# Two cross-attention layers on one core: turning the softmax probabilities by DMA, in a schedule written out step by step

## The chip, the cores and the metric

The kernel runs on one core of a Trainium2 chip. The metric is the device time of one execution in microseconds (us). Lower is better. The time before is the median of three runs.

## What is computed

The input x is (4, 2048, 512) in fp32, the context (4, 77, 512). Layer 0 normalises x and the context (with a scale and a shift per column), projects queries, keys and values, and attends with 16 heads of 32 columns over the 77 context rows. Its result is added to x. Layer 1 takes that sum as its query and the raw context as keys and values, adds biases, projects the heads' result by `W_o`, adds the query back and normalises the rows. Cut to what matters:

```
# layer 0
xn = layernorm(x, gamma_x, beta_x); fn = layernorm(xf, gamma_f, beta_f)
q, k, v = xn @ Wq, fn @ Wk, fn @ Wv
w = softmax(einsum('bthd,bnhd->btnh', q, k) * scale, axis=2)
x = x + einsum('btnh,bnhd->bthd', w, v)
# layer 1
Q, K, V = x @ Wq.T + bq, ctx @ Wk.T + bk, ctx @ Wv.T + bv
attn = softmax(Q K^T / sqrt(D_K), axis=-1)
x = (attn V) @ W_o.T + b_o + x
out = (x - mean) / sqrt(var + LN_EPS) * ln_gamma + ln_beta
```

## The kernel before

The 8192 rows of x are cut into 16 blocks of 512 rows, each of 4 tiles of 128 rows. A **unit** is one tile, 8 of the 16 heads and one layer, so a block has 8 units per layer and the program 256. A **round** `m` works on layer 0 of block `m` and on layer 1 of block `m - 1`: 16 steps, one unit each. Names that end in a pair (HI, LO) hold a number as two halves, the rounded value and the rest; a product of two such pairs is three matmuls (high by high, high by low, low by high).

A unit goes through these lines. `make_scores` (L725) multiplies queries by keys, 6 matmuls of 308 columns, into the tile `scores` of PSUM (the matmul results' memory). `find_top` (L1109) takes each head's maximum on DVE, `subtract_top` (L1117) subtracts it into `prob` in SBUF, `exponent` (L902) exponentiates on ACT. `turn_prob` (L735) turns the 128x640 fp32 probabilities by 5 transposes of TensorE into `turned` in PSUM. `prob_high` (L907, ACT) and `prob_low` (L1124, DVE) split that into two fp16 halves, each in two instructions. `weigh_values` (L753) multiplies by the values and by a column of ones, 15 matmuls of 66 or 99 columns, into `heads_out`. `invert` (L1132) and `norm_heads` (L1146) divide on DVE.

Between units lie the **items** of a plan, 24 per round: `zT`, `xT`, `cT` (L691) turn a tile by 4 transposes, `qa`, `qb` (L597) project queries of layer 0 and 1, `wo` (L705) projects the heads' result, each by 12 matmuls of 512 columns with fp32r operands. ACT's `take_high` (L864, L866) and DVE's `take_low` (L1080, L1086, L1089) split or take each result. Row statistics run on DVE (L1032, L1094), the reciprocal roots in four small POOL instructions (L475 to L481); `add_x` (L518), `bias_x1` (L530) and `finish` (L539, L541) are POOL's wide ones. `renew_kv` (L894, L897) copies a block's keys and values on ACT, five instructions per block and layer. SP issues all DMAs: `load`, `keep` (x kept a second time by a copy in SBUF, L424) and `store`; before the first unit it places the values with 12 issues per layer (L394).

The order on each engine is written out by hand: the plan is a dictionary from step to items, and per step PE does the transposes of this unit, the values of the last one, the scores of the next but one, and the items:

```python
                        if now:
                            turn_prob(*now)
                        if last:
                            weigh_values(*last)
                        ...
                        if after_next:
                            make_scores(*after_next, a_item_before(m, layer, u))
```

Rounds 2 to 13 are a hardware loop (`pe.Fori(2, STEADY)`), the others are written out.

Of the kernel before, what the change touches and what calls it, by code (L numbers as in the profile page):

```python
# [7 lines left out]
F32R = mybir.dt.float32r  # L25
# [5 lines left out]
P = 128  # L31
HI, LO = 0, 1
X0, X1 = 0, 1


class Order:

    def __init__(self, in_round, where, first):
        self.in_round, self.where, self.first = in_round, where, first

    def done(self, kind, t, b):

        m = b + self.where[kind, t]
        if isinstance(m, int):
            return sum(len(self.in_round(i)) for i in range(self.first, m)) + self.in_round(m).index((kind, t)) + 1
        n = len(self.in_round(2))
        before = sum(len(self.in_round(i)) for i in range(self.first, 2))  # L50
        return m * n + (before - 2 * n + self.in_round(2).index((kind, t)) + 1)

    def before(self, kind, t, b):

        n = self.done(kind, t, b) - 1
        return None if isinstance(n, int) and n == 0 else n


def build(nc, x, ctx_in, ctxT_in, wq0, wk0, wv0, gx, bx, gf, bf, w1T, bq1, bk1, bv1, woT, bo, lng, lnb, out):
# [17 lines left out]
    SCALE = 1.0 / float(np.sqrt(np.float32(HD)))  # L77
    BC = B * C
# [11 lines left out]
    def is_int(n, top):  # L90

        return isinstance(n, int) and n <= top
# [3 lines left out]

    plan = {(0, 0): ("cT2", "wo1"), (0, 1): ("xT3", "wo2"), (0, 2): ("cT3", "qb0"), (0, 3): (None, "wo3"),
# [3 lines left out]

    plan_0 = {(0, 2): (None, "zT0"), (0, 3): (None, "zT1"), (0, 4): (None, "zT2"), (0, 5): (None, "zT3"),
              (0, 6): (None, "qa0"), (0, 7): (None, "qa1"), (1, 0): (None, "qa2"), (1, 1): (None, "qa3"),
              (1, 2): ("xT0", "xT1"), (1, 3): ("xT2", None)}
# [5 lines left out]
    def plan_of(m):  # L120
        return {0: plan_0, BLOCKS: plan_16, BLOCKS + 1: plan_17}.get(m, plan) if isinstance(m, int) else plan
# [6 lines left out]
    def exists(b):  # L128

        return not isinstance(b, int) or 0 <= b < BLOCKS  # L130
# [1130 lines left out]
```

## Time and profile before

| | |
|---|---|
| median of 3 runs | 1289.88 us (1289.14 to 1291.12) |
| span of the profiled execution, first to last instruction | 1289.3 us |
| mean granted TensorE clock | 0.985 |
| PE busy | 1191.2 us, 92% |
| DVE busy | 1083.5 us, 84% |
| ACT busy | 788.4 us, 61% |
| POOL busy | 481.4 us, 37% |

The profiled execution's span is 0.6 us under the median. A matmul's busy time overlaps the next one's, so that 92% is an upper figure for PE. The distance from one group's start to the next is what a group costs in a full queue.

### The profile page before, as it was taken

Reading aid. Unit: us, or ns where it says so; the run is one execution under the profiler, and the core shown is the slowest. Engines: PE = TensorE matmul, PEld = TensorE weight load, DVE = VectorE, ACT = ScalarE, POOL = GpSimd, SP = SyncE. Lnnn points to the kernel's source line nnn. Section 1 sums busy time; section 2 is a strip of 40 time slices with the busy share of each in tenths; the row PEclk is TensorE's granted clock in tenths of the full one; section 3 lists DMA queues with packets and bytes.
Section 4 is the critical chain, followed back from the end, with each engine's and each line's share of the span. In section 5 each row is a group of like instructions: output and inputs, shape, how many; then the busy total and the mean of one; then the engine's idle time right before and its main releaser. Section 6 shows DMA issues by size and latency. Waiting matters only on the chain.

```text
span 1289.3 us, 29725 instructions
## 1 busy us (share of the span) xinstructions
PE 1191.2 (92%) x9968; PEld 983.4 (76%) x9968; DVE 1083.5 (84%) x2371; ACT 788.4 (61%) x1407; POOL 481.4 (37%) x783
## 2 busy tenths in 40 slices
PE   5877899999999999999999999999999999999796
PEld 4656688787787878788787888788787878788674
DVE  5757888888888888888888888888888888888875
ACT  3345665757566666667566666766666666665542
POOL 5202313525262433526252433525252342515242
PEclk9979999999999999999999999999999999999998
DMA  6343010202011020202011020202011020100001
GB/s 211 70 92 125 22 53 18 83 9 81 16 50 39 24 73 16 81 8 73 24 41 49 24 73 8 89 8 73 16 41 56 16 81 9 59 9 26 9 17 42
DMA packets 53620, 61.88 MB, mean 48 GB/s; under 512 B 24085, under 2 KB 24597, under 8 KB 53577
## 3 DMA queue, kind: packets, MB, share of 16 engines
q1 hardware_dynamic: 53577, 61.31, 15.0%
q8 instruction: 27, 0.44, 0.1%
q14 instruction: 16, 0.13, 0.0%
HBM read 26.44 MB, written 16.78 MB: 34 GB/s over the span
## 4 chain that ended last, share of the span: by engine, by line
PE 68%; DVE 17%; issue 7%; ACT 3%; SPq 2%; DMA 2%; DVEq 0%; POOL 0%; POOLq 0%; ACTq 0%
PE misc L597 27%; PE misc L705 14%; PE scores L725 10%; PE turned L735 7%; PE heads_out L753 6%; DVE xT L1089 4%; DVE probT L1124 3%; DVE top L1109 3%; PE scores L691 3%; SPq L394 2%; DVE prob L1117 2%; ACT q_all L864 1%; DVE x L1146 1%; DMA xin<-xnew 1%; DVE rden L1132 1%
## 5 line engine op out<-in xcount | busy, mean ns | idle before, releaser
L597 PE MATMUL misc<-xT,w_q 128*128 128x512 f32 x1476 | 388.9, 408 | 11.3 <-DVE xT L1089 9.9
L597 PEld LDWEIGHTS misc<-xT,w_q 128*128 128x128 f32 x1476 | 268.7, 189 | 72.7 <-DVE xT L1089 14.7
L725 PE MATMUL scores<-k_now,q_all 128*128 128x308 f16 x1536 | 246.2, 297 | 23.5 <-DVE xT L1089 17.3
L907 ACT ACTIVATE probT<-turned 128x384 f16<-128x384 f32 (+1 forms) x512 | 194.3, 434 | 119.0 <-PE turned L735 118.6
L1124 DVE TENSOR_TENSOR probT<-turned,probT 128x384 f16<-128x384 f32 (+1 forms) x512 | 235.9, 461 | 4.1 <-ACT probT L907 4.0
L902 ACT ACTIVATE prob<-prob 128x616 f32<-128x616 f32 x256 | 184.9, 722 | 51.5 <-DVE prob L1117 51.0
L1117 DVE TENSOR_TENSOR prob<-scores,top 128x616 f32<-128x616 f32 x256 | 203.4, 795 | 12.4
L735 PE MATMUL turned<-ident,prob 128*128 128x128 f32 x1280 | 185.1, 276 | 25.0 <-DVE probT L1124 21.2
L705 PE MATMUL misc<-w_o,cT 128*128 128x512 f32 x756 | 201.8, 410 | 0.1
L1109 DVE TENSOR_REDUCE top<-scores 128x8 f32<-128x616 f32 x256 | 199.8, 781 | 1.2 <-PE scores L725 1.1
L735 PEld LDWEIGHTS turned<-ident,prob 128*128 128x128 f32 x1280 | 151.8, 141 | 60.3 <-DVE probT L1124 17.1
L753 PE MATMUL heads_out<-v_now,probT 128*128 128x66 f16 (+1 forms) x3840 | 184.5, 200 | 3.5 <-DVE zc L1146 2.7
L725 PEld LDWEIGHTS scores<-k_now,q_all 128*128 128x128 f16 x1536 | 132.7, 98 | 70.6 <-DVE xT L1089 20.3
L753 PEld LDWEIGHTS heads_out<-v_now,probT 128*128 128x128 f16 x3840 | 176.5, 98 | 8.5 <-DVE zc L1146 3.8
L864 ACT ACTIVATE q_all<-misc,cols 128x512 f16<-128x512 f32 x123 | 84.6, 688 | 155.9 <-PE misc L597 155.9
L530 POOL TENSOR_TENSOR x1b<-x,rows_bc 128x512 f32<-128x512 f32 x64 | 82.2, 1286 | 216.9 <-DVE zc L1080 216.9
L705 PEld LDWEIGHTS misc<-w_o,cT 128*128 128x128 f32 x756 | 137.4, 190 | 28.2 <-DVE cT L1089 0.5
L475 POOL TENSOR_TENSOR rstd<-mv,eps 128x1 f32<-128x1 f32 (+1 forms) x129 | 25.4, 197 | 353.9 <-DVE mv L1037 262.9
L1086 DVE SCALAR_TENSOR_TENSOR q_all<-misc,cols,q_all 128x512 f16<-128x512 f32 x123 | 92.3, 751 | 69.2 <-ACT q_all L864 65.4
L518 POOL TENSOR_TENSOR x<-x,xin 128x512 f32<-128x512 f32 x64 | 82.1, 1283 | 125.0 <-DVE x L1146 125.0
L539 POOL TENSOR_TENSOR zc<-zc,rows_bc 128x512 f32<-128x512 f32 x61 | 77.7, 1274 | 69.3 <-ACT zc L873 69.3
L866 ACT ACTIVATE cT<-scores 128x512 fp32r<-128x512 f32 x63 | 37.7, 598 | 94.1 <-PE scores L691 94.0
(117 smaller groups left out, 1402.8 us busy)
## 6 DMA issues: line engine op xcount, KB each, us to landing
xnew<-x SPq DMA_DIRECT2D x64, 256.0 KB, 2.7
xin<-xnew SPq DMA_DIRECT2D x64, 256.0 KB, 2.7
result<-zc SPq DMA_DIRECT2D x64, 256.0 KB, 2.0
x1b<-w_turned SPq DMA_DIRECT2D x2, 1024.0 KB, 8.6
x<-w_turned SPq DMA_DIRECT2D x1, 1024.0 KB, 6.7
x<-wk SPq DMA_DIRECT2D x1, 1024.0 KB, 8.2
x1b<-wv SPq DMA_DIRECT2D x1, 1024.0 KB, 5.3
x<-wq SPq DMA_DIRECT2D x1, 1024.0 KB, 5.4
```

The lines of the kernel that those rows point to most:

```text
L597: mm = pe.matmul(dst, w[a][:, k, g * P:(g + 1) * P], act[b][:, k, :], start=(n == 0), stop=(n == 3 * KC - 1))
L705: mm = pe.matmul(bank, cT[i][:, k, t * P:(t + 1) * P], w_o[j][:, k, :], start=(n == 0), stop=(n == 3 * KC - 1))
L725: mm = pe.matmul(scores[:, half, g, 0:GK], q[i][:, 2 * half + g, t * P:(t + 1) * P], k_now[layer][:, j, 2 * half + g, :], start=(r == 0), ...
L735: mm = pe.transpose(turned[:, c // 3, c % 3 * P:(c % 3 + 1) * P], prob[u % 2][:, c * P:(c + 1) * P], ident[:])
L753: mm = pe.matmul(y[:, h0 * VW:h1 * VW], pt[i][u % 2][:, c * P:(c + 1) * P], vnow(layer, j, half, s, h1 - h0), start=(c == 0 and i == HI an ...
L864: act.activation(dst, src, ACT.Identity, bias=cols[:, bias_col[kind], t:t + 1]).then_inc(s_high, 1)
L902: act.activation(p, p, ACT.Exp).then_inc(s_exp, 1)
L907: act.activation(probT[HI][u % 2][:, a:z], turned[:, part, 0:z - a], ACT.Copy).then_inc(s_phigh, 1)
L1086: dve.scalar_tensor_tensor(dst, src, cols[:, bias_col[kind], t:t + 1], high, ALU.add, ALU.subtract).then_inc(s_low, 1)
L1109: dve.tensor_reduce(mx, s, AX.X, ALU.max).then_inc(s_top, 1)
L1117: dve.tensor_tensor(prob[u % 2][:, 0:UK].rearrange("p (g h c) -> p g h c", g=2, c=C), s, mx.unsqueeze(3).to_broadcast([P, 2, GH, C]), ALU. ...
L1124: dve.tensor_tensor(probT[LO][u % 2][:, a:z], turned[:, part, 0:z - a], probT[HI][u % 2][:, a:z], ALU.subtract).then_inc(s_plow, 1)
```

## The change

It takes the transposes of the probabilities from TensorE. In SBUF, ACT now writes the fp16 high half (`prob_high`, L733), and POOL the low half (`prob_low`, L435), both into `halves` (128 x 2 x 640, fp16). SP then issues one transposing DMA per unit (`turn_prob`, L331) from `halves` into `probT`. The values are weighed two steps after the unit's own (before: one). `turned` is gone, and its PSUM banks go to `misc`, which has three. All items go through `misc` in turn.

Operands of all projections are fp16 pairs in place of fp32r pairs; weights are scaled by 8, and what reads the result divides by 8. The bias `bo` goes into the values' bias of layer 0 (and out of the queries' bias), so `bias_x1` goes. x is loaded into two buffers and not copied in SBUF, so `keep` goes. Keys and values are renewed once per batch (4 blocks). The plan has new steps, the first and last rounds are 8 steps shorter each, and no hardware loop is left: every round is written out. Layer 1 of block 0 follows its layer 0 without steps that have no unit.

In TensorE's queue, a step of round 2 before (`turned` and `scores` are PSUM tiles, `misc` is an item's result):

```order
L735 MATMUL turned<-ident,prob 128x128 x5
L753 MATMUL heads_out<-v_now,probT 128x66 x3
L753 MATMUL heads_out<-v_now,probT 128x99 x3
L753 MATMUL heads_out<-v_now,probT 128x66 x3
L753 MATMUL heads_out<-v_now,probT 128x99 x3
L753 MATMUL heads_out<-v_now,probT 128x66 x3
L725 MATMUL scores<-k_now,q_all 128x308 x6
L705 MATMUL misc<-w_o,cT 128x512 x12
L735 MATMUL turned<-ident,prob 128x128 x5
```

and a step with two transposing items now:

```order
L576 MATMUL scores<-k_now,q_all 128x308 x6
L589 MATMUL heads_out<-v_now,probT 128x66 x3
L589 MATMUL heads_out<-v_now,probT 128x99 x3
L589 MATMUL heads_out<-v_now,probT 128x66 x3
L589 MATMUL heads_out<-v_now,probT 128x99 x3
L589 MATMUL heads_out<-v_now,probT 128x66 x3
L538 MATMUL misc<-ident,zn 128x128 x8
L576 MATMUL scores<-k_now,q_all 128x308 x6
```

The 5 transposes are gone, scores come first, and transposing items stand in pairs.

In SP's queue, a late round before:

```order
L432 DMA result<-zc 128x512
L424 DMA xin<-xnew 128x512
L432 DMA result<-zc 128x512 x2
L424 DMA xin<-xnew 128x512
L432 DMA result<-zc 128x512
L424 DMA xin<-xnew 128x512 x2
```

and a round now:

```order
L331 DMA_TRANSPOSE probT<-halves 128x10x128 x7
L337 DMA result<-zc 128x512
L331 DMA_TRANSPOSE probT<-halves 128x10x128 x2
L337 DMA result<-zc 128x512
L331 DMA_TRANSPOSE probT<-halves 128x10x128
L323 DMA xin<-x 128x512
L331 DMA_TRANSPOSE probT<-halves 128x10x128
L337 DMA result<-zc 128x512
L331 DMA_TRANSPOSE probT<-halves 128x10x128
L323 DMA xin<-x 128x512
```

Loads and stores now stand behind transposes in the same queue, and each transpose is issued only when its unit's low half is made.

In POOL's queue, a stretch of a middle round before:

```order
L518 TENSOR_TENSOR x<-x,xin 128x512
L475 TENSOR_TENSOR rstd<-mv,eps 128x1
L477 TENSOR_TENSOR rstd<-rstd,minus_half 128x1
L479 TENSOR_TENSOR shift<-mv,rstd 128x1
L481 TENSOR_TENSOR shift<-zero,shift 128x1
L539 TENSOR_TENSOR zc<-zc,rows_bc 128x512
L541 TENSOR_TENSOR zc<-zc,rows_bc 128x512
```

and three steps now:

```order
L428 TENSOR_TENSOR zc<-zc,rows_bc 128x512
L430 TENSOR_TENSOR zc<-zc,rows_bc 128x512
L435 TENSOR_TENSOR halves<-prob,halves 128x616
L382 TENSOR_TENSOR rstd<-mv,eps 128x1
L384 TENSOR_TENSOR rstd<-rstd,minus_half 128x1
L386 TENSOR_TENSOR shift<-mv,rstd 128x1
L388 TENSOR_TENSOR shift<-zero,shift 128x1
L421 TENSOR_TENSOR x_0<-x_0,xin 128x512
L435 TENSOR_TENSOR halves<-prob,halves 128x616
L428 TENSOR_TENSOR zc<-zc,rows_bc 128x512
L430 TENSOR_TENSOR zc<-zc,rows_bc 128x512
L435 TENSOR_TENSOR halves<-prob,halves 128x616
```

Every step of POOL now ends with a low half that a unit needs.

The diff, cut to its core:

```diff
+    steady = {0: [("wo", 1, 2)], 1: [("cT", 2, 2), ("qb", 1, 1)], 2: [("wo", 2, 2)], 3: [("cT", 3, 2), ("qb", 2, 1)],
+              4: [("wo", 3, 2)], 5: [("qb", 3, 1)], 6: [("zT", 0, -1), ("zT", 1, -1)],
+              7: [("zT", 2, -1), ("zT", 3, -1)], 8: [("qa", 0, -1)], 9: [("xT", 0, 0), ("xT", 1, 0)],
+              10: [("qa", 1, -1)], 11: [("xT", 2, 0), ("xT", 3, 0)], 12: [("qa", 2, -1)],
+              13: [("cT", 0, 1), ("qa", 3, -1)], 14: [("wo", 0, 1)], 15: [("cT", 1, 1), ("qb", 0, 0)]}
...
-        w_q0 = [sb(f"w_q0_{i}", [P, KC, D], F32R) for i in range(2)]
+        w_q0 = [sb(f"w_q0_{i}", [P, KC, D], F16) for i in range(2)]
...
+        halves = [sb(f"halves{i}", [P, 2, UP], F16) for i in range(2)]
+        probT = [sb(f"probT{i}", [P, 2, CH, P], F16) for i in range(2)]
...
+            def turn_prob(layer, b, u):
+
+                n = nth(layer, b, u)
+                sp.wait_ge(s_plow, n)
+                if n > 2:
+                    sp.wait_ge(s_pv, n - 2)
+                sp.dma_start_transpose(probT[u % 2][:].rearrange("p i c r -> p (i c) r"),
+                                       halves[u % 2][:].rearrange("p i u -> p (i u)")).then_inc(s_turned[u % 2], 16)
...
+            def prob_low(layer, b, u):
+
+                pool.wait_ge(s_phigh, nth(layer, b, u))
+                pool.tensor_tensor(halves[u % 2][:, LO, 0:UK], prob_all[:, u % 2, 0:UK], halves[u % 2][:, HI, 0:UK],
+                                   ALU.subtract).then_inc(s_plow, 1)
...
+            def prob_high(layer, b, u):
+                n = nth(layer, b, u)
+                act.wait_ge(s_exp, n)
+                if n > 2:
+                    act.wait_ge(s_turned[u % 2], (unit_no[layer, b, u] + 1) // 2 * 16 - 16)
...
+                act.activation(halves[u % 2][:, HI, 0:UK], prob_all[:, u % 2, 0:UK], ACT.Copy).then_inc(s_phigh, 1)
...
+            def round_(m):
+                for s in steps_of.get(m, range(16)):
+                    ahead, last = unit_at(m, s, 2), unit_at(m, s, -2)
+                    if ahead:
+                        make_scores(*ahead)
+                    if last:
+                        weigh_values(*last)
+                    for item in items_at(m, s):
+                        do_item(*item)
...
-            def prob_low(layer, b, u, part):
-                a, z = ((0, 3 * P), (3 * P, UP))[part]
-                dve.wait_ge(s_phigh, 2 * unit(layer, b, u) - 1 + part)
-                dve.tensor_tensor(probT[LO][u % 2][:, a:z], turned[:, part, 0:z - a], probT[HI][u % 2][:, a:z],
-                                  ALU.subtract).then_inc(s_plow, 1)
```

## Rows read from the trace of the kernel before

**Rows 1.** The page: the span, each engine's busy time, and TensorE's granted clock.
```profile
span 1289.3 us, 29725 instructions
PE 1191.2 (92%) x9968; PEld 983.4 (76%) x9968; DVE 1083.5 (84%) x2371; ACT 788.4 (61%) x1407; POOL 481.4 (37%) x783
...
PEclk9979999999999999999999999999999999999998
```

**Rows 2.** The page: the chain that ended last, shares of the span by engine.
```profile
PE 68%; DVE 17%; issue 7%; ACT 3%; SPq 2%; DMA 2%; DVEq 0%; POOL 0%; POOLq 0%; ACTq 0%
```

**Rows 3.** Stretch, us, busy PE PEld DVE ACT POOL, clock, DMA share, GB/s: two rounds.
```profile
289.00:362.08 73.08, 70.65 (x613) 58.80 (x610) 64.05 (x145) 47.36 (x87) 29.11 (x48) 1.00 0.13 43
...
581.32:654.40 73.08, 70.67 (x614) 58.82 (x611) 64.08 (x145) 47.39 (x87) 29.09 (x48) 1.00 0.12 43
```

**Rows 4.** The chain in order of time: start, duration, what; one step of a round.
```profile
596.37 0.79 PE scores L725 x6
597.15 2.81 PE misc L597 x12
599.96 0.55 PE turned L735 x5
600.51 0.55 PE heads_out L753 x15
```

**Rows 5.** Timeline of PE: an item of 4 transposes, and the group behind it.
```profile
607.07 0.60 PE L691 MATMUL misc<-ident,zc 128*128 128x128 f32 x4
607.51 0.71 PE L735 MATMUL turned<-ident,prob 128*128 128x128 f32 x5
```

**Rows 6.** Instructions by line and shape, DVE.
```profile
L1117 DVE TENSOR_TENSOR prob<-scores,top 128x616 f32<-128x616 f32 x256 | 203.4, 795 | 12.4
L1109 DVE TENSOR_REDUCE top<-scores 128x8 f32<-128x616 f32 x256 | 199.8, 781 | 1.2 <-PE scores L725 1.1
...
L1124 DVE TENSOR_TENSOR probT<-turned,probT 128x384 f16<-128x384 f32 x256 | 140.6, 549 | 4.1 <-ACT probT L907 4.0
...
L1124 DVE TENSOR_TENSOR probT<-turned,probT 128x256 f16<-128x256 f32 x256 | 95.6, 373 | 0.0
L1086 DVE SCALAR_TENSOR_TENSOR q_all<-misc,cols,q_all 128x512 f16<-128x512 f32 x123 | 92.3, 751 | 69.2 <-ACT q_all L864 65.4
...
L1146 DVE TENSOR_TENSOR zc<-heads_out,rden 128x256 f32<-128x256 f32 x128 | 52.7, 412 | 0.3 <-DVE rden L1132 0.2
```

**Rows 7.** The same view, ACT.
```profile
L902 ACT ACTIVATE prob<-prob 128x616 f32<-128x616 f32 x256 | 184.9, 722 | 51.5 <-DVE prob L1117 51.0
...
L907 ACT ACTIVATE probT<-turned 128x384 f16<-128x384 f32 x256 | 124.2, 485 | 119.0 <-PE turned L735 118.6
L907 ACT ACTIVATE probT<-turned 128x256 f16<-128x256 f32 x256 | 98.0, 383 | 0.0
...
L897 ACT ACTIVATE v_now<-v_all 128x1584 f16 x24 | 36.6, 1525 | 0.0
...
L894 ACT ACTIVATE k_now<-k_all 32x616 f16<-32x616 f16 x32 | 23.0, 718 | 0.6
```

**Rows 8.** The same view, POOL.
```profile
L530 POOL TENSOR_TENSOR x1b<-x,rows_bc 128x512 f32<-128x512 f32 x64 | 82.2, 1286 | 216.9 <-DVE zc L1080 216.9
```

**Rows 9.** Timeline of POOL: the four small instructions of a normalisation, first and next.
```profile
599.71 0.19 POOL L475 TENSOR_TENSOR rstd<-mv,eps 128x1 f32<-128x1 f32 x1
...
601.01 1.28 POOL L539 TENSOR_TENSOR zc<-zc,rows_bc 128x512 f32<-128x512 f32 x1
```

**Rows 10.** DMA issues: tiles, count, size, median us from issue to landing.
```profile
xin<-xnew SPq DMA_DIRECT2D x64, 256.0 KB, 2.7
```

**Rows 11.** Timeline of SP: the 12 issues that place a layer's values.
```profile
68.83 14.80 SPq L394 DMA_DIRECT2D v_all<-q_all  x12
```

**Rows 12.** DVE's maxima, one per unit: durations, first and last start.
```profile
L1109 DVE TENSOR_REDUCE top<-scores x256: 762/787/801, 89.4 to 1261.4; 128x8 f32<-128x616 f32 x128
```

**Rows 13.** Timeline of DVE: the eighth unit's maximum, and the ninth's.
```profile
113.07 0.79 DVE L1109 TENSOR_REDUCE top<-scores 128x8 f32<-128x616 f32 x1
...
137.06 0.80 DVE L1109 TENSOR_REDUCE top<-scores 128x8 f32<-128x616 f32 x1 [1.06 <-PE scores L725]
```

**Rows 14.** Busy time by stretch, the first round behind the loop.
```profile
1077.70:1150.78 73.08, 70.58 (x611) 58.89 (x610) 62.15 (x136) 47.41 (x87) 25.73 (x36) 1.00 0.08 30
```

More of the change, by code:

```diff
@@ new lines, in unit_at, with items_at @@
+    def unit_at(m, s, k=0):
+        at = step(m, s, k)
+        if at is None:
+            return None
+        layer, u = divmod(at[1], UNITS)
+        b = at[0] - layer
+        return (layer, b, u) if exists(b) else None
+    def items_at(m, s, k=0, only=None):
+        at = step(m, s, k)
+        if at is None:
+            return []
+        found = [(kind, t, at[0] - off) for kind, t, off in plans.get(at[0], steady).get(at[1], [])]
+        return [item for item in found if exists(item[2]) and only in (None, item[0])]
@@ new lines, in build, with nth, nth_item, nth_split @@
+    units = [unit_at(m, s) for m, s in sequence if unit_at(m, s)]
+    items = [item for m, s in sequence for item in items_at(m, s)]
+    unit_no = {unit: i + 1 for i, unit in enumerate(units)}
+    item_no = {item: i + 1 for i, item in enumerate(items)}
+    split_no = {item: i + 1 for i, item in enumerate(i for i in items if i[0] != "wo")}
+    def nth(layer, b, u):
+        return unit_no[layer, b, u]
+    def nth_item(kind, t, b):
+        return item_no[kind, t, b]
+    def nth_split(kind, t, b):
+        return split_no[kind, t, b]
@@ L356, in build @@
                 places.append((h, s + h - a, lo - h * C, hi - h * C, lo - P * j))
-        def bank_of(kind, t, b):
-            steps = plan_of(b + where[kind, t]).items()
-            u = next((u for (_, u), (at_a, _) in steps if at_a == f"{kind}{t}"), None)
-            if u is not None:
-                return scores[:, (u + 1) % 2, 0, :]
-            return turned[:, 1, :] if in_turned(kind, t, b) else misc[:]
         @block.sync
@@ L453, in _ @@
-            with sp.Fori(2, STEADY) as m:
-                round_(m)
-            for m in range(STEADY, BLOCKS + 2):
+            sp.wait_ge(s_bias[1], KC)
+            raw(6)
+            def round_(m):
+                for s in steps_of.get(m, range(16)):
+                    now, behind = unit_at(m, s), unit_at(m, s, -4)
+                    if now:
+                        turn_prob(*now)
+                    for _, t, b in items_at(m, s, -4, "wo"):
+                        store(t, b)
+                    if behind and behind[0] == 0 and behind[2] % 2 and exists(behind[1] + 2):
+                        load(behind[1] + 2, behind[2] // 2)
@@ L456, in _ @@
+            for m in range(FIRST, LAST + 1):
                 round_(m)
@@ L740, in weigh_values @@
             def weigh_values(layer, b, u):
-                n = unit(layer, b, u)
-                if not is_int(n, 1):
+                n = nth(layer, b, u)
+                if n > 1:
                     pe.wait_ge(s_norm, n - 1)
-                if u == 0:
-                    pe.wait_ge(s_kv[layer], b * RENEWALS + RENEWALS)
-                half, y = u % 2, heads_out
-                pt = probT
+                if u == 0 and b % PER_BATCH == 0:
+                    pe.wait_ge(s_kv[layer], b // PER_BATCH * RENEWALS + RENEWALS)
@@ L958, in _ @@
+            for m in range(FIRST, LAST + 1):
                 round_(m)
@@ L1229 @@
+            for m in range(FIRST, LAST + 1):
+                round_(m)
 _OUT = ((4, 2048, 512), "float32")
```

793 lines of the change are left out of this document (290 added, 503 removed), and 7 rows, old and new, of tables (plan, round_1).

## The prediction

> **What bounds the kernel now.** I read the page's busy shares first: TensorE (PE) is busy 92% of the span, DVE 84%, ACT 61%, POOL 37%, and the granted clock is at its full level, 2.4 GHz, but for the edges [rows 1]. The chain that ended last runs through PE for 68% and DVE for 17% of the span [rows 2]. The rounds in the middle are equal, 73.08 us each, with PE busy 70.65 and DVE 64.05 [rows 3]. So one round can stand for all, and I cost the change by the round.
>
> In a round the chain of a full step shows what each group costs when nothing is waited for: scores 0.79, a projection 2.81, the five transposes of the probabilities 0.55, the values 0.55 [rows 4]. An item of four transposes costs 607.51 - 607.07 = 0.44 [rows 5]. A round has 16 units, 12 projections and 12 transposing items: 16 x (0.79 + 0.55 + 0.55) + 12 x 2.81 + 12 x 0.44 = 30.2 + 33.7 + 5.3 = 69.2 us. The other 73.1 - 69.2 = 3.9 us are waits. PE is the bound, and what leaves its queue counts.
>
> **PE, removed.** 16 x 0.55 = 8.8 us of transposes per round.
>
> **PE, made cheaper.** A projection with fp16 operands is not in the trace, but fp16 scores are: 6 matmuls of 308 columns in 0.79 us [rows 4], 0.131 us each. By columns, 512 cost 0.218, 12 of them 2.62 against 2.81. Bounds: 2.81 (nothing gained) and 2.62 (pure scaling; a fixed part would lower it by a few hundredths). I take 2.62, since it is the same kind of operand: 12 x 0.19 = 2.3 us per round. New PE load: 16 x (0.79 + 0.55) + 12 x 2.62 + 5.3 = 21.4 + 31.4 + 5.3 = 58.1 us.
>
> **DVE.** Per unit it loses 549 + 373 = 922 ns [rows 6], 14.8 us of durations per round. Durations overlap slightly at their ends (the shapes of a round add to about 73.6 us where 64.1 are busy, a factor of 0.87), so 64.1 - 0.87 x 14.8 = 51.2 us remain. What waited on DVE waits less: 51 is under PE's 58.
>
> **ACT.** It loses 485 + 383 ns per unit, and gains one conversion of 616 columns, which I price as the exponential of the same shape, 722 ns [rows 7]. Renewals fall from every block to every fourth: 2 x (4 x 0.718 + 1.525) = 8.8 us per round [rows 7] become 2.2 on average. 47.4 - 13.9 + 11.6 - 6.6 = 38.5 us, off the path.
>
> **POOL.** It loses four `x1b` sums, 4 x 1.286 = 5.1 us, and gains 16 low halves of 616 columns. By columns from 512 in 1.286 us [rows 8] each is 1.55 us, 24.8 us per round. 29.1 - 5.1 + 24.8 = 48.8 us busy. It is under 58, but unevenly spread. The four small instructions take 601.01 - 599.71 = 1.3 us [rows 9]. In steps 4 to 8 and in step 10 POOL has one wide pair, or a normalisation and a sum, ahead of the low half: 1.55 + 2.6 = 4.1 us each. With 1.55 for step 9 the seven steps cost 26.2 us. PE's load in them is four steps with a projection (1.34 + 2.62 = 3.96) and three with two transposing items (1.34 + 0.88 = 2.22), 22.5 us. POOL falls 3.7 us behind there and catches up in steps 11 to 15, where it has far less.
>
> **SP and the transposing DMA.** This is the term that no row shows. One unit moves 128 x 1280 x 2 B = 328 KB. The nearest row is the copy from SBUF to SBUF on the same queue: 256 KB land 2.7 us after issue [rows 10]. That is the lower bound. The upper one is the placing of the values, whose rows are 1,056 B in pieces of 66 B: 12 issues over 616 partition rows, 650 KB in 14.8 us [rows 11], 44 GB/s. At that rate a unit takes 7.5 us. Scaled by bytes the copy gives 3.4; I take L = 4.0 us from issue to landing, near the copy, because rows stay whole on the source side. SP's issues of loads and stores stand in the same queue, but each has long been allowed to go when its turn comes (it waits on a step of POOL that the transpose ahead waits for too), so I cost them at nothing; without that cover each adds up to its landing time of 2.7 to one transpose, eight times a round.
>
> Two loops pass through L. The first spans two steps, since `halves` has two buffers: landing, `prob_high` 0.72, `prob_low` 1.55, issue, L, with 0.2 for signals: 0.72 + 1.55 + 4.0 + 0.2 = 6.5 us per two steps, 3.2 per step. The second spans three: values 0.55, invert 0.2, subtract 0.80 [rows 6], exponential 0.72, high 0.72, low 1.55, L, signals 0.3: 8.8 us, 2.9 per step. A round at 3.2 per step would take 52 us, less than 58.1. So neither decides on average, but in steps 6 to 11, at 3.1 us of PE load on average, the first is level with PE, and together with POOL's lag of 3.7 us something must show. Two steps of slack between a low half and its values, about 7 us less L, cover part of it. I keep the 3.9 us of waits that a round has now; their causes change (now DVE, then POOL and the landing). A round then takes 58.1 + 3.9 = 62.0 us.
>
> **Code written out.** No loop is left. The first round behind the loop, written out, keeps PE busy 70.58 of 73.08 us, as those in it do 70.67 [rows 14, 3], so I cost this at nothing; what hides it is that instructions are fetched ahead.
>
> **Edges.** The first maximum stands at 89.4 us and the last at 1261.4 [rows 12]; 28 us follow it. I keep 89.4 for the start. Between the eighth and ninth maximum lie 24 us, a stretch without units [rows 13], and a like one lies near the end, since the plan there mirrors the start. These go, at the price of more items per unit: each of the two half rounds has 8 units (8 x 1.34 = 10.7 us) and 4 projections with some transposes (12.3), 23 us of PE, and I take 3.5 us per step, 28 us, since L and the weights' conversion stand in them. The second and the last full round have two and one projections fewer, together 10 us less. After the last half round come two units' values and the chain of the last projection, 25 us.
>
> **Sum.** 89.4 + 28 + 15 x 62.0 - 10 + 28 + 25 = 1090 us against the span of 1289.3. The median of the runs is 0.6 above the span, so the forecast is 1091 us.
>
> **A rule against it.** The row of the copy says a transfer of this size need not exceed 4 us [rows 10]. The Trainium skill, page "VectorE: DVE Perf Modes", section "The three transpose paths", gives 1309 ns for one 128x128 transpose by DMA and 390 by TensorE, and its rules give DMA the second place where PSUM will do. No run here shows it. Opposed to it, the Trainium skill, page "Advanced Engine Details and Errata", section "X-Bar Transpose (TRN2)", calls transposes as fast as regular DMAs.
>
> **The rivals.**
> A. *The landing takes 6 us.* The first loop is then 8.5 us per two steps, above every pair of steps of PE (at most 3.96 + 4.4). A round takes 8 x 8.5 = 68 us, the 16 steps of the edges 0.5 us more each: 1091 + 15 x 6 + 8 = 1189 us. For it: the issue of a transposing DMA is unknown, and six of eight steps in the middle have a 256 KB transfer in the same rings. Against it: the copy's 2.7.
> B. *Nothing but PE.* L near 3 and POOL's lag hidden: no waits are left, 1091 - 15 x 3.9 = 1032 us. Against it: POOL's 26.2 us in seven steps where PE has 22.5.
> C. *Slower: the queue of transposes is the bound.* If small pieces decide, one transpose holds the engines 7.5 us as at the placing [rows 11], and units follow each other at that pace: 89 + 256 x 7.5 + 25 = 2034 us. The change stops paying when a step takes (1289 - 114) / 256 = 4.6 us, that is when transposes follow each other at over 4.6 us, or when L exceeds 2 x 4.6 - 2.5 = 6.7 us. For it: transposing writes scatter each source row over 128 partitions. Against it: the transfer is one instruction over 128 partitions and not a copy by elements.
> D. *Slower: ten blocks one after the other.* If a DMA turns its ten 128x128 blocks in turn, a unit takes ten times a block. With the landing of the smallest comparable transfer (2.7 us) as the dearest block this would be 27 us per unit, 7000 us. By the 1309 ns that the Trainium skill gives on the page "VectorE: DVE Perf Modes" it would be an estimated 13.1 us per unit and about 3470 us.
>
> **Chances.** The forecast's case has 0.50, A 0.22, B 0.13, C 0.12, D 0.03. A measurement here tells changes of over 0.2% (2.6 us) apart; next to nothing lies within that. Faster 0.84 (forecast, A, B, less a hundredth), same 0.01, slower 0.15. The range of 8 in 10 takes in B, the forecast's case and A with landings somewhat over 6 us (at 6.5 us: 70 us per round, 1221; POOL's low half dearer by a fifth adds some 15): 1025 to 1240 us. It leaves out C and D and the far ends of the others.
>
> **What would show it.** Right: no `turned`; middle rounds of 62 us, TensorE busy near 58 of them; projections 2.6 us apart; transposing DMAs landing in about 4 us; POOL busy near 49 us per round and without a gap in steps 4 to 8; idle PE in steps 7 to 11 ahead of `heads_out`. Rival A: PE waits for the transposing DMA in every step, and ACT's `prob_high` with it. B: rounds of 58. C or D: SP's issues back to back and longer than 4.6 us, PE idle in each step. The prediction is wrong if POOL's low half takes much over 1.6 us, if DVE stays above 58 us per round, or if the granted clock falls in the middle rounds.

## The result, and the profile after

The changed kernel is slower: a median of 1366.4 us over four runs (1363.8 to 1373.8) against 1289.9, a ratio of 1.060 [1.057, 1.063], in brackets the 95% interval. The forecast was 1091 us. The profiled execution took 1366.0 us, its span is 1363.0.

| | before | after | forecast |
|---|---|---|---|
| median, us | 1289.9 | 1366.4 | 1091 |
| one round in the middle | 73.2 | 76.1 | 62.0 |
| eighth maximum, from the start | 113.1 | 120.2 | 117.4 |
| from the eighth to the 248th maximum (15 rounds) | 1097.9 | 1142.2 | 920 |
| last eight units, and what follows them | 50.5 + 28 | 57.7 + 42.9 | 28 + 25 |
| mean granted clock of TensorE | 0.985 | 0.944 | no fall |

A round is here and below the distance between the starts of the eighth and the 248th of DVE's maxima, divided by 15. The page after, whose lines answer to [rows 1]:

```profile
span 1363.0 us, 23535 instructions
...
PE 1064.8 (78%) x8720; PEld 655.7 (48%) x8720; DVE 873.3 (64%) x1733; ACT 694.9 (51%) x1031; POOL 737.8 (54%) x975
...
PEclk9888899999999999999999989999999999998878
...
PE 65%; DVE 20%; issue 4%; ACT 2%; DMA 2%; POOL 1%; SPq 0%; DVEq 0%; POOLq 0%; ACTq 0%
```

Every engine but POOL does less than before, and none is near its limit: PE 78% where it was 92, DVE 64% where it was 84. The share of the chain that lies on DMA is 2%, on POOL 1%. So nothing here points to the bound named in the forecast or to those of its rivals; the kernel waits. The digits of the granted clock say little, since a 9 is anything from 90% up. The 15 rounds as a whole say more: the kernel before, then the kernel after, with the columns of [rows 3]:

```profile
113.07:1210.95 1097.88, 1052.10 (x9065) 874.30 (x9065) 954.79 (x2133) 705.23 (x1278) 421.33 (x683) 1.00 0.12 41
...
120.21:1262.40 1142.19, 922.22 (x7852) 573.73 (x7851) 756.62 (x1537) 615.73 (x924) 661.78 (x863) 0.97 0.42 96
```

Per round PE is busy 61.5 us (before: 70.1) and idle 14.7 us (before: 3.1), at a clock of 0.97 in place of 1.00. One round of the kernel after:

```profile
621.50:697.50 76.00, 61.57 (x532) 38.34 (x530) 51.18 (x104) 43.75 (x65) 45.15 (x62) 0.98 0.41 98
```

DVE's 51.18 us of work are the forecast's 51.2 (50.4 on average over the 15 rounds). PE is idle for 14.4 of the 76 us. What PE waits for in the whole trace, by total, count and longest:

```profile
PE misc L556 <- DVE cT L889: 143.1, 64, 6.5
PE misc L468 <- DVE zT L889: 38.9, 15, 3.2
PE misc L538 <- DVE zT L889: 29.5, 16, 2.0
PE scores L576 <- DVE q_all L886: 20.9, 17, 2.6
PE scores L576 <- DVE prob L916: 18.0, 18, 5.7
```

All five are waits for DVE, and they make 250 of the 298 us in which PE has no work. The largest stands ahead of each of the 64 `wo` projections. PE and DVE over the same steps; start, duration, what, and in brackets the idle time ahead and what ended it:

```profile
597.91 0.95 PE L576 MATMUL scores<-k_now,q_all 128*128 128x308 f16 x6
598.70 0.71 PE L589 MATMUL heads_out<-v_now,probT 128*128 128x66 f16 x15
601.41 2.75 PE L556 MATMUL misc<-w_o,cT 128*128 128x512 f16 x12 [1.99 <-DVE cT L889]
...
611.89 4.15 PE L556 MATMUL misc<-w_o,cT 128*128 128x512 f16 x12 [1.99 <-DVE cT L889]
```

```profile
597.60 0.77 DVE L908 TENSOR_REDUCE top<-scores 128x8 f32<-128x616 f32 x1
599.45 0.21 DVE L925 RECIPROCAL rden<-heads_out 128x8 f32<-128x8 f32 x1 [1.09 <-PE heads_out L589]
599.58 0.76 DVE L916 TENSOR_TENSOR prob<-scores,top 128x616 f32<-128x616 f32 x1
600.25 0.42 DVE L934 TENSOR_TENSOR x<-heads_out,rden 128x256 f32<-128x256 f32 x1
600.58 0.68 DVE L889 TENSOR_TENSOR cT<-misc,cT 128x512 f16<-128x512 f32 x1
601.18 0.74 DVE L886 SCALAR_TENSOR_TENSOR q_all<-misc,cols,q_all 128x512 f16<-128x512 f32 x1
```

This is the whole case in ten rows. The `cT` that `wo` reads was turned by PE in the step before; only DVE's low half (0.68 us) is missing. But DVE takes its queue in order, and `round_` puts `invert` of the unit two steps back ahead of it. `invert` reads what PE's values of this same step write. So DVE stands still for 1.09 us until PE is through with the values, then does `rden`, the subtraction, `norm_heads`, and only then the `cT` that PE needs next: 601.41 - 599.45 = 2.0 us, in which PE has nothing. Each waits for the other in turn. The same happens once per block ahead of the first `qa`, with the low halves of two `zT` in the place of `cT`. PE, and DVE's last work ahead of that `qa`:

```profile
550.15 0.66 PE L538 MATMUL misc<-ident,zn 128*128 128x128 f32 x4 [2.02 <-DVE zT L889]
...
554.74 4.44 PE L468 MATMUL misc<-zT,w_q 128*128 128x512 f16 x12 [2.59 <-DVE zT L889]
```

```profile
553.31 1.28 DVE L889 TENSOR_TENSOR zT<-misc,zT 128x512 f16<-128x512 f32 x2
```

Here two idle stretches, 2.02 and 2.59 us, stand with 2.0 us of work between them, and a price comes on top: the 12 matmuls take 4.44 us in place of 2.75, since the clock stood at 1.2 GHz for a part of them. In the 15 rounds that befell 12 of the 14 first `qa` (4.2 to 5.3 us), but only 4 of the 56 `wo`; the one at 611.89, with 4.15 us, is such an exception. So the waits ahead of `wo` cost their 2.0 us each and seldom the clock; the clock falls mostly behind the waits for `zT`.

### The profile page after: what moved, and what is told of

Read it like the earlier page. It is cut to its first block, busy times and chain, and to the rows that moved or that the text cites. A ratio compares the mean times of both kernels' runs of the same rounds, so it can differ in the third digit from the quotient of the medians.

```text
span 1363.0 us, 23535 instructions
## 1 busy us (share of the span) xinstructions
PE 1064.8 (78%) x8720; PEld 655.7 (48%) x8720; DVE 873.3 (64%) x1733; ACT 694.9 (51%) x1031; POOL 737.8 (54%) x975
## 4 chain that ended last, share of the span: by engine, by line
PE 65%; DVE 20%; issue 4%; ACT 2%; DMA 2%; POOL 1%; SPq 0%; DVEq 0%; POOLq 0%; ACTq 0%
PE misc L468 26%; PE misc L556 14%; PE scores L576 13%; PE heads_out L589 9%; DVE prob L916 6%; PE misc L538 3%; DVE cT L889 3%; DVE x L934 2%; DVE zT L889 2%; DVE q_all L886 2%; DVE stat L834 1%; DVE zc L934 1%; DMA probT<-halves 1%; POOL halves L435 1%; DMA result<-zc 1%
## 5 line engine op out<-in xcount | busy, mean ns | idle before, releaser
L435 POOL TENSOR_TENSOR halves<-prob,halves 128x616 f16<-128x616 f32 x256 | 346.8, 1355 | 504.5 <-ACT halves L733 504.0
L556 PE MATMUL misc<-w_o,cT 128*128 128x512 f16 x768 | 193.6, 406 | 143.1 <-DVE cT L889 143.1
L468 PE MATMUL misc<-zT,w_q 128*128 128x512 f16 x768 | 201.7, 420 | 42.5 <-DVE zT L889 38.9
L733 ACT ACTIVATE halves<-prob 128x616 f16<-128x616 f32 x256 | 183.5, 717 | 16.9 <-DMA probT<-halves 9.2
L556 PEld LDWEIGHTS misc<-w_o,cT 128*128 128x128 f16 x768 | 74.5, 102 | 236.1 <-DVE cT L889 149.2
L468 PE MATMUL misc<-xT,w_q 128*128 128x512 f16 x768 | 177.2, 381 | 6.2 <-DVE xT L889 4.7
L468 PEld LDWEIGHTS misc<-zT,w_q 128*128 128x128 f16 x768 | 77.4, 105 | 140.7 <-DVE zT L889 40.6
L468 PEld LDWEIGHTS misc<-xT,w_q 128*128 128x128 f16 x768 | 74.1, 98 | 84.9 <-DVE xT L889 4.9
L430 POOL TENSOR_TENSOR zc<-zc,rows_bc 128x512 f32<-128x512 f32 x61 | 77.3, 1267 | 4.8
L384 POOL TENSOR_TENSOR rstd<-rstd,minus_half 128x1 f32<-128x1 f32 (+1 forms) x129 | 72.4, 561 | 10.1
L428 POOL TENSOR_TENSOR zc<-zc,rows_bc 128x512 f32<-128x512 f32 x61 | 77.3, 1267 | 0.9 <-ACT zc L694 0.9
```

The source lines that it names most:

```text
L435: pool.tensor_tensor(halves[u % 2][:, LO, 0:UK], prob_all[:, u % 2, 0:UK], halves[u % 2][:, HI, 0:UK], ALU.subtract).then_inc(s_plow, 1)
L468: mm = pe.matmul(dst, w[a][:, k, g * P:(g + 1) * P], act[b][:, k, :], start=(n == 0), stop=(n == 3 * KC - 1))
L556: mm = pe.matmul(bank, cT[i][:, k, t * P:(t + 1) * P], w_o[j][:, k, :], start=(n == 0), stop=(n == 3 * KC - 1))
L733: act.activation(halves[u % 2][:, HI, 0:UK], prob_all[:, u % 2, 0:UK], ACT.Copy).then_inc(s_phigh, 1)
```

## The experiments

The theory was now: **the order on DVE**, an instruction that waits for this step's PE work standing ahead of the low halves, costs the time. The rivals: the **landing** of the transposing DMA, a **clock** that falls by itself, or a dependence that no order on DVE can lift. Ratios are to the kernel before.

**The splits first.** For steps whose items are not `wo`, the low halves go to the head of DVE's step.

```diff
+                    early = any(item[0] != "wo" for item in made)
+                    if early:
+                        for item in made:
+                            take_low(*item)
                     if ahead:
                         find_top(*ahead)
                     ...
-                    for b, t in wo:
-                        take_low("wo", t, b)
+                    if not early:
+                        for b, t in wo:
+                            take_low("wo", t, b)
                     ...
-                    for item in made:
-                        if item[0] != "wo":
-                            take_low(*item)
```

> The changed kernel with one edit: DVE takes the low halves of the last step's items at the start of its step, ahead of the maximum, the inversion, the subtraction and the division. Theory Q (the items that PE waits for are queued on DVE behind an inversion that itself waits for the values of the same step, 2.0 us four times a round for wo and 2.0 to 2.6 us at zT and qa, and the clock falls after it): these waits go, 8 us of wo, about 4 of zT and qa and 2 of clock out of a round of 76, so 62 to 63 us per round and about 1150 us, range 1110 to 1200, clock back to 0.98. Theory L (the loop over the landing of the transposing DMA sets the pace): no change, 1350 to 1375. Theory P (POOL's low half): no change.

Measured: 1336.3 us, 1.036 [1.034, 1.038], 75.9 us per round. That is a miss by 186 us, and the trace shows why. The waits of this kernel (PE's largest, and DVE's own):

```profile
PE scores L576 <- DVE prob L916: 139.3, 92, 4.4
...
DVE q_all L886 <- ACT q_all L687: 139.3, 96, 6.9
```

DVE now waits for ACT's high half of a projection that PE has only just ended, with the maximum and the subtraction behind it, and PE's next scores wait for that subtraction. On DVE and then on PE:

```profile
573.77 0.75 DVE L886 SCALAR_TENSOR_TENSOR q_all<-misc,cols,q_all 128x512 f16<-128x512 f32 x1 [1.78 <-ACT q_all L687]
574.44 0.79 DVE L908 TENSOR_REDUCE top<-scores 128x8 f32<-128x616 f32 x1
575.14 0.20 DVE L925 RECIPROCAL rden<-heads_out 128x8 f32<-128x8 f32 x1
575.26 0.80 DVE L916 TENSOR_TENSOR prob<-scores,top 128x616 f32<-128x616 f32 x1
```

```profile
576.12 0.96 PE L576 MATMUL scores<-k_now,q_all 128*128 128x308 f16 x6 [1.98 <-DVE prob L916]
```

The `wo<-cT` wait had fallen from 143.1 to 34.9 us, but stretches of 2 us came back ahead of the scores. The theory had named one instruction that is too early; the edit put another into its place.

**The inversion later.** `subtract_top(*ahead)` is moved ahead of `invert(*last)`, nothing else.

> The changed kernel with one edit: DVE subtracts the maximum before it inverts the denominators, so the subtraction of the next unit no longer waits for the values of this step, and the splits come as late as before less the 0.75 us of the subtraction. Theory Q: six waits per round shorten by 0.75 us, about 4.5 us, with a little of the clock: 71 us per round, 1290 us, range 1260 to 1330. Theory L: the exponential starts 1.3 to 4 us earlier in every step, and with it the transpose; the loop of two steps does not hold the inversion, so no change. A theory that only the long loop (values, inversion, subtraction, exponential, halves, landing, values) counts: it is cut here, and the kernel falls as low as with the splits first.

Measured: 1281.0 us, 0.993 [0.992, 0.995], 71.0 us per round; the expectation held. The wait ahead of `wo` is 1.45 us where it was 1.99:

```profile
563.11 2.75 PE L556 MATMUL misc<-w_o,cT 128*128 128x512 f16 x12 [1.45 <-DVE cT L889]
```

One exchange of two instructions on DVE takes 85 us off: 64 x 0.54 = 35 us ahead of the `wo`, up to 22 by less time at the lower clock (112.7 us in the whole trace against 155.9, half of the difference), and the rest by other waits: the four others shown above are shorter by 28 us together, and one of 6.1 us is new.

**Both.** The first edit and the second together.

> Both edits together on the changed kernel. Theory Q: PE has 58.1 us of work per round and few waits left, 60 to 62 us per round, 1090 to 1140 us; clock 0.98. Theory L or P: no lower than 1300.

Measured: 1322.2 us, 1.026 [1.024, 1.029], 74.8 us per round, 182 us above the expected range. As the first edit alone, this one has splits at the head of the step, and it is 41 us slower than the second edit alone, from which it differs in that only. So the head of the step is the wrong place for them.

**Half turned.** Of the ten blocks the DMA turns the five of the high halves; the low part of the probabilities' product is zero and so left out of the result.

```diff
-                sp.dma_start_transpose(probT[u % 2][:].rearrange("p i c r -> p (i c) r"),
-                                       halves[u % 2][:].rearrange("p i u -> p (i u)")).then_inc(s_turned[u % 2], 16)
+                sp.dma_start_transpose(probT[u % 2][:, HI], halves[u % 2][:, HI]).then_inc(s_turned[u % 2], 16)
```

> The changed kernel, but the transposing DMA moves the high halves alone (128 x 640 in place of 128 x 1280); the low halves in probT are zero, so the low part of the probabilities is left out of the result. All other work is done. Theory Q: the landing is not on PE's way but for 3 us in all (heads_out waited 3.2 us for it), so 1355 to 1370 us. Theory L: the landing falls from 3.0 us towards 2.3, and with it each pair of steps by 0.7, 5.6 us per round: 1280 us.

Measured: 1368.0 us, 1.060 [1.058, 1.062]: no change against the kernel after. SP's issues and landings, first of the kernel after:

```profile
L331 SPq DMA_TRANSPOSE probT<-halves x256: 1276/1324/2167, 96.2 to 1331.4; - x128
...
DMA to landing us min/median/max: 2.9/3.0/5.0
```

and of this one:

```profile
L331 SPq DMA_TRANSPOSE probT<-halves x256: 1199/1201/2159, 97.3 to 1333.6; - x128
...
DMA to landing us min/median/max: 2.4/2.4/4.3
```

The landing became 0.6 us shorter 256 times and nothing came of it. The landing as the cause falls.

**The splits between.** All low halves stand behind the subtraction and ahead of the inversion: behind all that the next scores need, ahead of what waits for this step's values.

```diff
-                    if last:
-                        invert(*last)
                     if ahead:
                         subtract_top(*ahead)
-                    for b, t in wo:
-                        take_low("wo", t, b)
+                    for item in made:
+                        take_low(*item)
+                    if last:
+                        invert(*last)
```

> The changed kernel; DVE's step is now maximum, subtraction, low halves of the last step's items, and only then the inversion that waits for the values, and the division. After the miss with the splits first (1336 against 1150: DVE then waits in front of the maximum for ACT's high half of a projection that PE has just ended, and the subtraction that PE's scores wait for comes late: 139 us at scores), theory Q2: both the subtraction and the splits have to stand ahead of the inversion, in this order. Then the waits of wo (1.45 us, four per round, with the inversion late) go to zero, those of zT and qa fall to about 1 us each: 61 to 64 us per round, 1135 us, range 1100 to 1180, clock 0.98. Rival S (each order only shifts the wait, as the other two did, since DVE's whole queue is the bound): 1265 us or more.

Measured: 1148.5 us, 0.891 [0.889, 0.893], 63.7 us per round, within the range; the clock came to 0.965 and not to 0.98. The same instructions, in the same number, as in the kernel after; 218 us come from their order alone. What PE waits for now:

```profile
PE misc L468 <- DVE zT L889: 37.1, 15, 2.8
...
PE misc L556 <- DVE cT L889: 20.2, 20, 2.3
```

**The turning a step earlier.** DVE's order is that of the kernel after; the plan turns `cT` one step earlier, so that two steps lie between it and `wo`.

```diff
-    steady = {0: [("wo", 1, 2)], 1: [("cT", 2, 2), ("qb", 1, 1)], 2: [("wo", 2, 2)], 3: [("cT", 3, 2), ("qb", 2, 1)],
+    steady = {0: [("wo", 1, 2), ("cT", 2, 2)], 1: [("qb", 1, 1)], 2: [("wo", 2, 2), ("cT", 3, 2)], 3: [("qb", 2, 1)],
     ...
-              10: [("qa", 1, -1)], 11: [("xT", 2, 0), ("xT", 3, 0)], 12: [("qa", 2, -1)],
-              13: [("cT", 0, 1), ("qa", 3, -1)], 14: [("wo", 0, 1)], 15: [("cT", 1, 1), ("qb", 0, 0)]}
+              10: [("qa", 1, -1)], 11: [("xT", 2, 0), ("xT", 3, 0)], 12: [("qa", 2, -1), ("cT", 0, 1)],
+              13: [("qa", 3, -1)], 14: [("wo", 0, 1), ("cT", 1, 1)], 15: [("qb", 0, 0)]}
```

> The changed kernel with DVE's order as it is, but in the plan each transposing item cT stands one step ahead, so that two steps lie between cT and its wo in place of one. Theory Q2: the four waits of wo, 2.0 us each, and the fall of the clock behind them go, 9 to 10 us of 76 per round; zT and qa keep theirs: 66 us per round, 1210 us, range 1180 to 1250. Rival S: 1340 or more.

Measured: 1243.7 us, 0.964 [0.960, 0.968], 67.9 us per round, within the range. The same wait is attacked from the other end, and `wo<-cT` falls from 143.1 to 35.9 us. This is a second, independent showing that the pair of `cT` and `wo` makes a large part of the loss: 123 us. One part of the expectation failed: the clock did not come back. Its mean was 0.941, and in the 15 rounds it stood at 1.2 GHz for 75 us, beside 78 in the kernel after. The waits for `zT` had stayed as they were (39.4 and 29.7 us), and 8 of the 14 first `qa` still took 4.0 to 5.2 us.

**Both of these.** Splits between, and `cT` earlier.

> Both: cT one step ahead in the plan, and DVE's order maximum, subtraction, splits, inversion, division. Theory Q2: wo no longer waits in either, so this is within 15 us of the order alone, 1100 to 1180 us. Rival S: 1265 or more.

Measured: 1133.9 us, 0.878 [0.875, 0.881], 63.0 us per round: within 15 us of the splits between, as expected if both lift the same wait. What is left of waits stands once per round ahead of the first `qa`:

```profile
608.22 4.44 PE L468 MATMUL misc<-zT,w_q 128*128 128x512 f16 x12 [2.80 <-DVE zT L889]
```

**`zT` earlier too.** The last edit, with the four `zT` items spread so that a step lies between the last of them and `qa`; the first `xT` moves into that step.

```diff
-              4: [("wo", 3, 2)], 5: [("qb", 3, 1)], 6: [("zT", 0, -1), ("zT", 1, -1)],
-              7: [("zT", 2, -1), ("zT", 3, -1)], 8: [("qa", 0, -1)], 9: [("xT", 0, 0), ("xT", 1, 0)],
+              4: [("wo", 3, 2), ("zT", 0, -1)], 5: [("qb", 3, 1), ("zT", 1, -1)], 6: [("zT", 2, -1), ("zT", 3, -1)],
+              7: [("xT", 0, 0)], 8: [("qa", 0, -1)], 9: [("xT", 1, 0)],
```

> The kernel with cT one step ahead and DVE's splits between subtraction and inversion, and in the plan the transposing items of the next block spread: zT0 and zT1 behind the projections of steps 4 and 5, zT2 and zT3 in step 6, xT0 in step 7, xT1 in step 9. What is left in a round of 63 us is one wait of 2.8 us in front of the first qa, where DVE has two splits, a unit and statistics in each of two short steps, and the half clock in the projection behind it (4.4 us in place of 2.75). Theory Q2: both go, 4.5 us per round in 13 rounds: 1075 us, range 1060 to 1100, clock 0.98. Rival S (DVE's load, which does not change, holds the round): 1125 or more.

Measured: 1101.4 us, 0.854 [0.852, 0.856], 60.6 us per round. The expected range ended at 1100. The wait ahead of `qa` went, and the low clock with it: the 15 rounds have 10 us at 1.2 GHz where the version before had 44. That should have given 4.5 us per round; it gave 2.3, since other waits grew: the one ahead of the values for DVE's `norm_heads` went from 4.4 to 18.9 us in the whole trace. This is the fastest version that computes the whole result, 188 us under the kernel before, with every part of the change in it. Its page:

```profile
span 1096.2 us, 23535 instructions
...
PE 1003.8 (92%) x8720; PEld 638.3 (58%) x8720; DVE 933.2 (85%) x1733; ACT 687.3 (63%) x1031; POOL 737.2 (67%) x975
```

The count of instructions is that of the kernel after, 23535. PE is back at the 92% of [rows 1]. The 15 rounds as a whole, in the columns of [rows 3]:

```profile
118.87:1028.27 909.40, 872.89 (x7859) 558.54 (x7858) 812.91 (x1538) 608.13 (x925) 661.02 (x863) 0.99 0.55 120
```

That is 58.2 us of PE per round, the forecast's 58.1, and 2.4 us without work.

With the order mended, three parts of the change could be priced one by one, each as an edit of this last version (1101.4 us).

**Keys and values renewed for each block again.** `RENEWED` lists the blocks ahead of which they are copied: all but block 1 for layer 0, and all but the last for layer 1.

```diff
+    RENEWED = [[b for b in range(BLOCKS) if b != 1], [b for b in range(BLOCKS) if b != BLOCKS - 1]]
     ...
-                    if (m + 1) % PER_BATCH == 0:
+                    if m + 1 in RENEWED[0]:
     ...
-                    if (m - 1) % PER_BATCH == 0:
+                    if m - 1 in RENEWED[1]:
```

> The same as the kernel with zT spread, but keys and values are renewed for nearly every block as before the change (block 1 of layer 0 and the last of layer 1 keep their batch's, which are the same). That puts back about 6.6 us of ACT's work per round, in steps 0, 1, 4, 8, 9 and 11. Theory Q2: ACT is off the way but for what it delays in splits: 0 to 15 us slower. Rival: ACT's queue is as delicate as DVE's, 30 us or more slower.

Measured: 1119.5 us, 0.868 [0.865, 0.870], 61.7 us per round. It costs 18 us, just over the "off the path" of the one theory and under the other's. The forecast had given the rarer renewal nothing; it is worth 1.0 us per round.

**Half turned, again.** The edit of the fourth experiment, with the same part of the product left out.

> The kernel with zT spread, with only the high halves turned (the low part of the probabilities is left out of the result; all other work is done). With the waits on DVE gone the landing may show: ACT waited 25 us in all for it in the kernel with cT ahead. Theory Q2: 0 to 15 us faster. Theory L: 40 us or more faster.

Measured: 1096.7 us, 0.850 [0.848, 0.852]: 5 us less. Even where PE waits little for DVE, the landing is nearly covered.

**The transposes back on PE.** Each unit gets five 128x128 transposes ahead of its values, beside the DMA, which stays.

```diff
+                for _ in range(CH):
+                    pe.transpose(heads_out[:, 384:512], ident[:], ident[:])
```

> The kernel with zT spread, with five transposes of 128x128 (of a constant, into unused columns of heads_out) put back on PE in front of each unit's values: what the change took off PE, without its other effects. The result is not touched. Theory Q2 (once the order on DVE is right PE's work sets the pace): 256 times 0.55 us, 141 us, less what falls into waits, so 1215 to 1245 us. Rival S (DVE's queue sets it): under 1160 us.

Measured: 1200.1 us, 0.930 [0.928, 0.931], 67.2 us per round. One round, in the columns of [rows 3]:

```profile
366.00:432.00 66.00, 65.98 (x603) 46.08 (x601) 55.48 (x104) 42.69 (x64) 44.52 (x59) 1.00 0.51 110
```

PE has no gap left in this round. The forecast's PE load of 58.1 us and its 8.8 for the transposes make 66.9, and 67.2 were measured. So these two terms were right, and what the DMA takes off PE is worth 99 us once DVE lets PE use it. That is less than the expected 114 to 144: 6.6 us per round, since PE's remaining waits were partly filled by the transposes: over the 15 rounds 0.8 us per round are idle in place of 2.4.

**A filled wait.** The kernel after, with 15 transposes of the identity ahead of the wait for `cT` at each `wo`, where PE stood idle for 2.0 us. The question was whether the clock stays up then.

```diff
                 else:
+                    for _ in range(15):
+                        pe.transpose(bank[:, 0:P], ident[:], ident[:])
                     pe.wait_ge(s_low, nth_item("cT", t, b))
```

> The changed kernel with its waits as they are, but each wait of wo is filled by 15 transposes of a constant into the bank that wo then overwrites, 1.6 us of the 2.0 us. Nothing waits for less. The granted clock of 0.944 and the projections of 4.15 us behind the waits are then put to the test: if the clock falls by PE's idling, it rises towards 0.98 and the time falls, by up to 40 us, to 1325 to 1350; if these transposes do not count for the clock, or it falls for another reason, 1360 to 1375 us.

Measured: 1355.1 us, 1.049 [1.047, 1.051], with a clock of 0.941 in the profiled execution against 0.944. The wait was filled:

```profile
582.35 1.83 PE L551 MATMUL misc<-ident 128*128 128x128 f32 x15
584.42 2.76 PE L558 MATMUL misc<-w_o,cT 128*128 128x512 f16 x12 [0.24 <-DVE cT L891]
```

and the time at 1.2 GHz in the whole trace was 162.3 us, not less than the 155.9 of the kernel after. This does not show that transposes fail to hold the clock up, because the edit fills the waits ahead of `wo` alone, and the clock falls mostly behind those for `zT`. In the 15 rounds none of the 56 filled `wo` took over 2.9 us (4 did in the kernel after, 9 in the one with half turned), while 13 of the 14 first `qa`, whose waits were not filled, took 4.2 to 5.3, and the rounds had 102 us at 1.2 GHz against 78. What it does show: most of the clock's fall does not come from the waits ahead of `wo`. Whether a filler in the waits for `zT` would hold the clock stays untested. The source of the 11 us stays open too. Over the four executions of each the clock was 0.941 to 0.952 here and 0.936 to 0.945 in the kernel after, which by an estimate from the difference of the means (0.005 of 1360 us) accounts for at most 7 of them.

## Why the prediction was wrong

**The step that failed** stands in two sentences: "What waited on DVE waits less: 51 is under PE's 58", and "I keep the 3.9 us of waits that a round has now". Both count an engine's load, and the load was right (51.18 measured). They do not ask what stands ahead of each instruction in DVE's queue, or when it can start. The values had moved to the same step as the item that follows them, `invert` waits for them, and the low halves stand behind `invert`. The four `wo` alone then cost 4 x 2.0 = 8.0 us per round, and the two waits for `zT` another 4.6. In numbers of the 15 rounds: PE is idle 14.7 us per round, where 3.9 were kept, which makes 10.8. PE is busy 61.5 us, where 58.1 were forecast, which makes 3.4. Together they are, but for rounding, the 14.1 us by which the round came out over the forecast. Of the 3.4, up to 2.5 are clock: it stood at 1.2 GHz for 78.5 us of these rounds and for 3.4 before, and the difference is worth at most half of itself, since work there takes twice as long. The other 0.9 is how this view counts, for before it shows 70.1 us busy for a counted load of 69.2. The low clock is a second miss, since the prediction priced no fall; but it follows the waits: edits of order and plan alone brought it from 78.5 to 10.2 us.

That it is the order is shown by three edits of different kinds: two instructions exchanged on DVE (-85 us), the splits moved between as well (-218 with that exchange), and the plan alone with DVE's order untouched (-123). None of the three has an instruction less than the kernel after.

**Point by point.**
- *PE's terms* were right. Scores are 0.79 apart (598.70 - 597.91), a projection takes 2.59 with fp16 operands (608.39 - 605.80 in the trace after) where 2.62 was taken, and the 66.9 us with the transposes back were measured as 67.2.
- *DVE's 51.2* was met in the kernel after, which waits much. In the mended version (1101.4 us) the same instructions keep DVE busy for 812.91 / 15 = 54.2 us per round, still under PE's 58.2. So the factor of 0.87 for overlapping durations is no constant, and that it fitted is in part luck.
- *The first loop* was compared with 3.1 us of PE's load in steps 6 to 11. The prediction's own terms give (4 x 2.22 + 2 x 3.96) / 6 = 2.8, so the loop's 3.2 stood above PE there, not level with it. It did not show, because the measured terms are smaller: 0.72 + 1.36 + 3.0 + 0.2 = 5.3 us per two steps.
- *The landing*, the term with the widest bounds, is 3.0 us, where 4.0 was taken from the copy's 2.7 [rows 10]; SP spends 1.32 us on each issue. Halving the transfer changed the time by nothing, and by 5 us in the mended version. Rivals A and C, which had 0.34 of the chance together, rested on a longer landing and did not happen; nor did D. Ten blocks land in 3.0 us, 0.3 us each; by the 1309 ns for one block, which the Trainium skill gives on the page "VectorE: DVE Perf Modes", section "The three transpose paths", ten of them one after the other would be an estimated 13.1. The measurement decides: the price of one block does not add up over a transfer of ten.
- *POOL's* low half takes 1.355 us where 1.55 was scaled by columns, and POOL is busy 44.1 us per round, forecast 48.8. It waited 504 us for ACT in the trace after, where a round of 76 us leaves it room, and still 248 us in the mended version, where PE waited for a turned tile 5.6 us in all. So the lag of 3.7 us in steps 4 to 10 did not reach PE.
- *ACT* is busy 41.0 us per round (615.73 / 15), forecast 38.5, with no effect that shows. Its rarer renewals are worth 18 us, forecast nothing.
- *The code written out* and *the start* cost what was said: the eighth maximum at 120.2 us against 117.4.
- *The end* was 57.7 + 42.9 us against 28 + 25. In the mended version it is 38.7 + 29.3, so the same waits make most of the difference there too, and 15 us of it were my sizing.
- *The sum* of the mended version: 118.87 + 909.40 + 38.67 + 29.26 = 1096.2 us, beside the forecast's 117.4 + 920 + 28 + 25 = 1090.4. With the waits lifted the total is near what the terms said. Part of that nearness is luck: the rounds came out 10.6 us under and the end 15 over, and the mended version has another plan than the one that was forecast.

The chance of 0.15 for slower came from a long landing. "If DVE stays above 58 us per round" stood among the signs of being wrong; DVE's load stayed under it, and the kernel was slow nonetheless. "If the granted clock falls in the middle rounds" stood there too and came true, but as a consequence of the waits. A sign that would have served is PE's wait ahead of `wo`, by what ends it.

## What to carry to other kernels

When a change moves a step of work to another place in a pipeline, write out for each engine with an ordered queue the instructions of one step with the time at which the input of each exists, and look for one that waits for work of this step ahead of one that the bounding engine needs next; an engine at 64% can hold one at 78%. The place for such work is behind what feeds the next step and ahead of what waits for this one: with the subtraction ahead of the inversion in all three, the splits at the head of the step gave 1322 us, behind the inversion 1281, and between the two 1148. And a slower total does not speak against the parts of a change: here the same parts gave 1101 us once DVE's order and the plan were mended.

## What was not expected of the hardware

- One transposing DMA of 128x1280 fp16 elements from SBUF to SBUF lands in 3.0 us and holds SP's queue for 1.32 us; with half the blocks it is 2.4 and 1.20. By an estimate from these two sizes, a straight line through both, 1.8 of the 3.0 us and 1.08 of the 1.32 do not depend on the size. The plain copy of 256 KB on the same queue took 2.7 [rows 10].
- Single idle stretches of 2.0 us ahead of `wo`, four per round, seldom went with a fall of the clock (4 of 56). Two stretches of 2.02 and 2.59 us, with 2.0 us of work between them, did so in 12 of 14 blocks: 12 matmuls took 4.2 to 5.3 us where they take 2.75. Before, the middle rounds had 1.00 with 3.1 us without work per round.
- Filling the stretches ahead of `wo` with transposes left the mean granted clock where it was (0.941 against 0.944), for most falls stand elsewhere; none of the 56 filled `wo` was slowed. The Trainium skill says on the page "TensorE: Matmul & The Clock Gate", section "Part 4: PE-mode transpose", that transposes do not count as a busy PE in the same way. No run here shows that, and these 56, if anything, lean the other way.
- The low half on POOL, two inputs of 616 columns, takes 1.355 us, only 0.07 more than a sum of 512 columns (1.286 [rows 8]); by columns it would be 1.55. The two differ in type as well: the low half reads fp16 beside fp32 and writes fp16.
